# A fused attention and feed-forward layer: reordering TensorE's and VectorE's work in the first sequence

**Profiler page.** One profiled execution on the slowest core, in us unless ns is written; L12 is line 12 of the kernel. 1 busy time (PEld: TensorE's weight loads), 2 busy tenths in 40 slices (PEclk: granted clock), 3 DMA queues, 4 the chain that ended last, 5 costly groups with the idle time before them and its releaser, 6 DMA issues.

```text
span 1085.2 us, 25236 instructions
## 1 busy us (share of the span) xinstructions
PE 1073.8 (99%) x9778; PEld 646.0 (60%) x9778; DVE 766.4 (71%) x1342; ACT 453.3 (42%) x807; POOL 202.8 (19%) x450
## 2 busy tenths in 40 slices
PE   9899999999999999999999999999999999999998
PEld 5556556565565656656565565655656556565654
DVE  6858677676776767677676775867857687676753
ACT  4741815427163361723618145181541716327131
POOL 2212203021030210302113021120212103021011
PEclk9999999999999999999999999999999999999999
DMA  7211202122021220202112021120212202120010
GB/s 238 46 50 43 70 15 58 39 53 58 16 56 43 53 53 24 74 18 53 53 33 78 8 56 47 37 74 15 58 39 48 63 15 58 39 58 15 10 30 20
DMA packets 90657, 51.88 MB, mean 48 GB/s; under 512 B 63121, under 2 KB 81809, under 8 KB 90641
## 3 DMA queue, kind: packets, MB, share of 16 engines
q1 hardware_dynamic: 89104, 49.70, 17.1%
q0 software_dynamic: 528, 1.05, 0.3%
q10 hardware_dynamic: 1008, 0.92, 0.3%
HBM read 28.45 MB, written 8.39 MB: 34 GB/s over the span
## 4 chain that ended last, share of the span: by engine, by line
PE 97%; DVE 1%; DMA 0%; issue 0%; POOL 0%; ACT 0%; POOLq 0%; DVEq 0%
PE ffn_ps L525 41%; PE ffn_ps L539 10%; PE att_ps L487 6%; PE att_ps L382 5%; PE s_ps L509 5%; PE ffn_ps L509 5%; PE s_ps L369 5%; PE att_ps L498 5%; PE att_ps L360 4%; PE s_ps L414 4%; PE att_ps L481 2%; PE s_ps L420 1%; PE att_ps L459 1%; PE att_ps L442 1%; PE att_ps L443 1%; DMA x1t<-x1p 0%
## 5 line engine op out<-in xcount | busy, mean ns | idle before, releaser
L525 PE MATMUL ffn_ps<-h,w 128*128 128x512 f16 x2048 | 467.6, 379 | 0.0
L525 PEld LDWEIGHTS ffn_ps<-h,w 128*128 128x128 f16 x2048 | 193.0, 98 | 230.3 <-issue 14.8
L1008 DVE SCALAR_TENSOR_TENSOR h<-ffn_ps,h 128x512 f16<-128x512 f32 x190 | 125.9, 676 | 131.5 <-ACT h L772 131.5
L772 ACT ACTIVATE h<-ffn_ps 128x512 f16<-128x512 f32 x190 | 108.7, 589 | 222.7 <-PE ffn_ps L525 222.7
L754 ACT ACTIVATE x1p<-x,c 128x256 f16<-128x256 f32 x64 | 32.5, 508 | 304.9 <-DVE x L993 304.9
L951 DVE TENSOR_TENSOR s_sb<-s_ps,causal 128x1024 f32<-128x1024 f32 x120 | 143.7, 1219 | 17.5 <-PE s_ps L420 17.5
L1206 POOL TENSOR_TENSOR rs<-mv,consts 128x1 f32<-128x1 f32 x64 | 12.7, 199 | 620.7 <-DVE mv L979 620.7
L539 PE MATMUL ffn_ps<-w,h 128*128 128x256 f16 x1024 | 114.5, 273 | 0.0
L957 DVE RECIPROCAL den<-den 128x256 f32<-128x256 f32 x60 | 104.7, 1745 | 7.0 <-ACT den L744 7.0
L539 PEld LDWEIGHTS ffn_ps<-w,h 128*128 128x128 f16 x1024 | 99.7, 98 | 14.2 <-DVE h L1008 0.2
L963 DVE TENSOR_TENSOR attn<-att_ps,den 128x256 f32<-128x256 f32 x60 | 25.5, 425 | 70.6 <-PE att_ps L487 70.6
(11 more groups left out here) (110 smaller groups left out, 1342.2 us busy)
## 6 DMA issues: line engine op xcount, KB each, us to landing
xw_sb<-x_w_dram SPq DMA_DIRECT2D x16, 512.0 KB, 4.6
x_sb<-x_dram SPq DMA_DIRECT2D x64, 128.0 KB, 2.1
out_dram<-y SPq DMA_DIRECT2D x64, 128.0 KB, 1.7
xt_sb<-x_t_dram SPq DMA_DIRECT2D x30, 256.0 KB, 2.9
h<-k_dram SPq DMA_DIRECT2D x1, 1024.0 KB, 8.4
h<-k_dram POOLq DMA_DIRECT2D x1, 1024.0 KB, 8.2
x1t<-x1p SPq DMA_TRANSPOSE x64, 2.6
xt_sb<-x_t_dram ACTq DMA_DIRECT2D x2, 256.0 KB, 3.5
```

Of the source, the lines that this page charges most:

```text
L525: mm = pe.matmul(ps[:], w1[:, d, m * P:(m + 1) * P], h1[:, h, d, :], start=(d == 0 and h == 0), stop=(d == FT - 1 and h == 1))
L772: act.activation(to[:, 0, m, :], of, ACT.Relu).then_inc(high_ready.sem, 1)
L1008: dve.scalar_tensor_tensor(out=to[:, 1, m, :], in0=of, scalar=0.0, in1=to[:, 0, m, :], op0=ALU.max, op1=ALU.subtract).then_inc(low_ready.s ...
```

**Old kernel.**

| what | value |
|---|---|
| time, median of 3 runs | 1088.55 us (1087.55 to 1088.76) |
| time of the profiled execution | 1087.05 us |
| span of the profiled execution | 1085.2 us |
| PE busy | 1073.8 us (99%) |
| DVE busy | 766.4 us (71%) |
| ACT busy | 453.3 us (42%) |
| POOL busy | 202.8 us (19%) |
| PE busy from 20 to 27 us | 5.63 of 7.00 us |
| PE busy from 27 to 42 us | 11.87 of 15.00 us |
| PE busy from 60 to 130 us | 70.00 of 70.00 us |
| granted TensorE clock, all of these stretches | 1.00 |

**Reference program.**

```python
def _phi(x):
    return jax.nn.softplus(x) + EPS
def step(carry, inp):
    kv, z = carry
    qt, kt, vt = inp
    kv = kv + jnp.einsum('bhd,bhe->bhde', kt, vt)
    z = z + kt
    num = jnp.einsum('bhd,bhde->bhe', qt, kv)
    den = jnp.einsum('bhd,bhd->bh', qt, z) + EPS
    return ((kv, z), num / den[..., None])
...
def _conn_dense(kernel_bool, x):
    w = jnp.where(kernel_bool, jnp.float32(1.0), jnp.float32(-1.0))
    return x @ w
h = jnp.concatenate([x, -x], axis=-1)
h = s0 * _conn_dense(k0, h)
h = jax.nn.relu(h) * 2
h = s1 * _conn_dense(k1, h)
h = jax.nn.relu(h) * 2
h = s2 * _conn_dense(k2, h)
...
x = _layernorm(x + _L0_attn_ref(x, L0_attn_Wq, L0_attn_Wk, L0_attn_Wv, L0_attn_Wo), axis=-1)
x = _layernorm(x + _L0_ffn_ref(x, ...), axis=-1)
```

**Patch.** On TensorE the turning of the first chunk's reciprocals, `spread(0)`, stands ahead of the second chunk's scores, and no longer behind them and behind the wait for `wo`. On DVE the two weight differences change places in the queue: `first_weights(0)` stands between the first chunk's `norm1` and the second division (it stood behind the mask of the third chunk), and `first_weights(1)` behind the last division (it stood behind the mask of the fourth chunk, ahead of the last division). No operation is added or removed.

```diff
@@ -576,9 +576,9 @@
                 sum_kv(open_kv)
                 few_denominators(1)
                 opening_weigh(0)
+                spread(0)
                 opening_scores(1)
                 pe.wait_ge(wo_in, 16)
-                spread(0)
                 project_out(0, 0)
                 spread(1)
                 opening_weigh(1)
@@ -1042,11 +1042,13 @@
                 opening_divide(0)
                 opening_mask(1, slice(0, PAIRS - 1))
                 norm1(0, 0)
+                first_weights(0)
                 for c in range(1, C):
                     opening_divide(c)
                     if c < C - 1:
                         opening_mask(c + 1, slice(0, PAIRS - 1))
-                        first_weights(c - 1)
+                    if c == C - 1:
+                        first_weights(1)
                     normalise1(0, c - 1)
                     norm1(0, c)
                     low_x1(0, c - 1)
```

**After the run.** The edit hardly moved the run time (-0.26%).

| | before | after |
|---|---|---|
| median of 15 runs each | 1088.53 us (1087.46 to 1089.62) | 1085.87 us (1085.33 to 1086.66) |
| ratio, 95% interval | | 0.9974 (0.9967 to 0.9981) |
| the profiled execution's own time | 1087.05 us | 1086.12 us |
| its span | 1085.2 us | 1084.3 us |

The two profiled executions are only 0.93 us apart. So the first profile shows a case of before that is better than the usual one, and the question is what the usual one looks like. The change acts ahead of the loop alone: from the loop's first feed-forward matmul to the end both profiled executions took 1038.3 us.

A forecast was written before the change was run, and what follows sets the result against it. Outside the first sequence TensorE was taken to bound the kernel, busy 99% of the span; the change counts once. 0.45 us (first move) + 0.4 us (second) = 0.8 us, so 1088.55 - 0.8 = 1087.7 us, range 1086.8 to 1088.7 us.

The forecast's parts named there:

- the most likely class: Whole kernel: a time within 0.2% of before, chance 0.94; faster by over 0.2% had 0.04, slower 0.02.
- the first move: TensorE, first sequence: reciprocals turned ahead of the second chunk's scores; GpSimd's cut and later chunks come 0.4 to 0.45 us earlier.
- The second move: DVE, last division: with the 0.82 us weight difference behind it, it starts when its numerators are complete, 0.4 us earlier.
- The feared loss: TensorE's 0.4 us idling delays scores beyond ScalarE; first gain vanishes, second lost behind DVE's statistics: 1088.9 us; slower, chance 0.02.

**Why the prediction was wrong: a pause and a clock drop that the one profile did not hold.**

**Outcome.** 1088.53 us became 1085.87 us, a gain of 2.66 us (ratio 0.9974, 0.9967 to 0.9981), where 0.8 us had been forecast. The direction was right; the time is outside the range of 1086.8 to 1088.7 us, and the most likely class, within 0.2%, was missed narrowly: the ratio is a gain of 0.26%.

**Main cause.** In a usual execution of the kernel before, TensorE's instruction stream pauses for about 1.2 us in the middle of the second chunk's scores, and the turning of the first reciprocals stood behind that place. Of five profiles with this order on TensorE four have the pause, with 1.03 to 1.30 us; the one that the prediction was read from has not. ScalarE, DVE and GpSimd waited behind the turning, so the whole pause was paid. TensorE then idled another 1.09 us for the first division, and its granted clock fell from 1.00 to 0.50. Turned ahead of the scores, the reciprocals pass the place before the pause, the copy, the widening and the division run ahead of it or during it, and the clock stays at full. With the turning moved alone the kernel took 1086.34 us against 1088.74 us (ratio 0.9982, 0.9973 to 0.9991); with the two weight differences moved on DVE alone 1088.31 us (0.9998, 0.9989 to 1.0007).

**The sum, step by step.** A second profile of the unchanged kernel, 1088.91 us, stands for the usual case. Between the addition on the compact denominators, the last point ahead of the change, and the loop's first feed-forward matmul it took 27.71 us, the kernel after 25.00 us. The difference of 2.71 us agrees with the measured 2.66 us and has three parts:

- Up to ScalarE's copy of the kept scores: 5.11 against 3.64 us, 1.47 us for the pause on the path. Of that, 1.19 us is TensorE standing; most of the rest is that the scores around the pause held the chain for 0.65 us (0.18 + 0.47) where the first profile of before has 0.35 us.
- From there to the third chunk's cut, GpSimd's masking of its copied scores: 6.27 against 5.41 us, 0.86 us for the clock. With the gap before the first projection filled with matmuls, the clock stayed at 1.00 and this stretch took 5.41 us. The timed runs agree with the size when they are sorted by their mean clock (the three profiles with the drop have 0.997, the five without it 0.999 or 1.000): of 65 timed executions of the unchanged kernel 45 had 0.998 or less and a median of 1088.87 us, 20 had 0.999 or more and a median of 1088.00 us. The kernel with the gap filled, 10 of 11 executions at 0.999 or more, took 1088.10 us. Against the executions of before beside it, which mix both kinds, that is 0.9996 (0.9987 to 1.0005), not resolved. All 15 runs of the kernel after had 0.999 or more.
- From the cut to the loop: 16.33 against 15.95 us, 0.38 us for the last division.

**The step that failed: the first move was put at 0.45 us.** The argument was that the turning starts half a microsecond earlier and that everything behind it shifts with it. Where no pause falls in, that is what happens: in the profiled execution with the turning moved alone, the stretch up to the copy took 3.21 us against 3.64 us in the first profile of before, 0.43 us less. (At 1085.31 us that execution was the fastest of its kernel's 11, whose median is 1086.34 us.) But the usual case of before holds the pause and the clock drop, which the prediction's sum put at nothing, and there the move is worth 1.47 + 0.86 = 2.33 us, near the 2.40 us between the medians with the turning moved alone. The size was read from one profiled execution of 1087.05 us, which was faster than each of the three timed runs beside it (1087.55 to 1088.76 us). That difference of 1.5 us to the median stood in the measurements and was not asked about. In the kernel after, on the other hand, a remaining pause of 0.43 us delays the scores' second half and takes back the 0.43 us; so the two first profiles show nothing of the first move, and comparing them alone would have led to the wrong conclusion that it is worth nothing.

**The second move was sized rightly at 0.4 us.** The 0.82 us weight difference no longer stands ahead of the last division, and TensorE's wait for that division fell from 1.03 to 0.64 us. Every profile with the second weight difference moved has 15.93 to 15.97 us in the last stretch, every one without it 16.32 to 16.36 us. The timed runs of this move alone (1088.24 us against 1088.74 us) have the same sign, but do not resolve it. Moving the first weight difference into DVE's gap did nothing that shows (15.93 against 15.97 us there, 6.33 us in both in the stretch before it), as forecast.

**The feared loss did not come.** The strongest argument for a slower kernel was that TensorE idles for the widened reciprocals and the scores come too late. It did idle, 0.34 us in the profile of after and as much in that of the turning moved alone. The execution with the turning moved alone still had ScalarE's copy 0.43 us earlier than the first profile of before, so this idling cost nothing of the first gain; what took it back in the profile of after was the pause.

**What the pause is.** It stands behind the 21st weight load from the first of the scores or of the turning, in all three orders of this work that were tried, so it belongs to a place in the stream and not to an operation. No run changed the number of instructions ahead of that place. Its end follows a single transfer of 0.02 MB on the queue for instructions:

| profiled kernel | transfer at | stream goes on at | pause |
|---|---|---|---|
| turning moved alone | 20.4 us | 22.85 us | none on the chain, 0.28 us between weight loads |
| before, first profile | 20.5 us | without a break | none |
| second weight difference moved | 21.1 us | 23.53 us | 1.08 us |
| turning in the middle of the scores | 21.4 us | 23.74 us | 0.23 us |
| before, gap filled | 21.5 us | 24.11 us | 1.03 us |
| before, profiled again | 21.6 us | 24.02 us | 1.19 us |
| after | 21.6 us | 24.05 us | 0.43 us |
| both weight differences moved | 21.6 us | 24.20 us | 1.30 us |

Where the transfer came at the same time and the pause still differs (0.43 and 1.30 us at 21.6 us), the stream had reached the place at another time: at 23.62 us in the kernel after, with the turning already done, and at 22.90 us with the old order. In the first profile of before the transfer came so early that the stream reached the place, at about 22.9 us, 2.4 us behind it and did not have to wait.

The part of the profile on DMA queues, for 0.1 us of the second profile of before (queue, kind: packets, MB, share of 16 engines):

```profile
q8 instruction: 1, 0.02, 69.8%
```

The stream goes on 2.3 to 2.6 us behind this transfer, whether it comes early or late. The first loads are ending about then: in the second profile of before the DMA engines moved 389 GB/s from 20.0 to 20.5 us and 152 GB/s from 21.0 to 21.5 us. That the pause is a wait for the next block of TensorE's code is the reading that fits all eight profiles. It was not tried by moving the transfer, so it stays an inference; that the pause is there, where it stands and what it cost is measured. The Trainium skill, page "Runtime: NRT & Kernel Launch", section "Instruction fetch mechanics", says that instructions are fetched in blocks of 16 KiB, 256 instructions, by a DMA queue of the sequencer, and that crossing such a boundary is "mostly hidden". The size agrees with the 0.02 MB here; the hiding does not, in this stretch, where up to 1.30 us showed.

**What the clock did.** TensorE stood for 1.19 us, worked for 1.1 us and stood again for 1.09 us; then, while it worked on the first projection, the granted clock fell to 0.50 and stayed there until 29.9 us. With either gap alone it stayed at 1.00: the first profile of before has the gap of 1.09 us without the pause, and the kernel with the second gap filled has a pause of 1.03 us without the gap. It also stayed with the turning ahead of the pause. The Trainium skill, page "TensorE: Matmul & The Clock Gate", section "Part 1: The HAM clock gate (the "warmup" mystery)", says that the gate has two states, half and full; the 0.50 and 1.00 here agree.

**What to carry to other kernels.**

Before sizing a change by one profile, compare the profiled execution's own time with the timed runs: here it was 1.5 us under the median. It lacked the pause and the clock drop, and the larger part of what the change gave was in these two. If an "issue" pause stands at the same instruction in several profiles, as here, treat it as a cost with a fixed place: put what other engines wait for ahead of it, and work that nobody waits for behind it. Where TensorE has two short gaps close together in an otherwise busy stretch, look at the granted clock in half-microsecond stretches, in more than one execution.

**What was not expected of the hardware.**

- A pause of TensorE's instruction stream of up to 1.30 us in straight code, behind the same weight load each time, varying with when a transfer of 0.02 MB for instructions was made (20.4 to 21.6 us).
- Gaps of 1.19 and 1.09 us, with 1.1 us of work between them, were followed by a granted clock of 0.50 until 29.9 us; it cost 0.86 us. With either gap alone the clock stayed at 1.00.
- The same kernel's executions differ by it: median 1088.00 us with a mean clock of 0.999 or more, 1088.87 us with 0.998 or less.
